# Attention block and whitening in one kernel: what stands between the last tile of y and the first whitened tile

### What is the reference?

```python
theta = x @ w_theta                      # 32 channels
phi = maxpool2x2(x @ w_phi)              # 32 channels, 1024 positions per image
g = maxpool2x2(x @ w_g)                  # 128 channels
y = sigma * (softmax(theta @ phi.T) @ g) @ w_out + x

f = y_flat - mean(y_flat)                # 256 x n, n = 65536
ff = f @ f.T / (n - 1)
ff = (1 - 1e-3) * ff + 1e-3 * eye(256)
L = cholesky(ff, lower=True)
out = (solve_triangular(L, eye(256)) @ f) * gamma + beta
```

### What does the change do?

There are five parts. (1) Three Newton turns in place of four, and the guard is 1e-8 in place of 1e-9. (2) GpSimd adds the four rows of the running sum down to one, VectorE does the same for the last y tile, and TensorE sums each over the partitions with one matmul in place of eight. (3) The fold, with its bias, is done in the summary, ahead of the branch; behind the branch it is repeated only with the elimination. (4) The first whitening tile is transposed during the last two turns of the second half, in place of filler matmuls, and split ahead of the branch. (5) ScalarE takes one square root of a constant ahead of its wait for the sums. In the whitening, the products of tile 0 now come first, then the transposes of tile 1.

```diff
-NEWTON_STEPS = 4
-SETTLED = 1e-9
+NEWTON_STEPS = 3
+SETTLED = 1e-8
...
-                    pe.wait_ge(s_ysum, 16 * last)
-                    for j in range(NC):
-                        pe.matmul(ps_st[0:1, 0, 0:C], ones[:, 0:1], y_sum[:, j, :], start=(j == 0), stop=False)
-                    for j in range(NC):
-                        sums = pe.matmul(ps_st[0:1, 0, 0:C], ones[:, 0:1], y_val[:, last % 3, j, :], start=False,
-                                         stop=(j == NC - 1))
-                    sums.then_inc(f_sum, 1)
+                    pe.wait_ge(f_early, 2)
+                    pe.matmul(ps_st[0:1, 0, 0:C], ones[:, 0:1], y_sum[:, 0, :], start=True, stop=False)
+                    pe.wait_ge(f_late, 1)
+                    pe.matmul(ps_st[0:1, 0, 0:C], ones[:, 0:1], late_sum, start=False, stop=True).then_inc(f_sum, 1)
...
+                    dve.tensor_reduce(late_sum, y_val[:, last % 3, :, :].rearrange("p j c -> p c j"), AX.X, ALU.add
+                                      ).then_inc(f_late, 1)
...
                     pool.wait_ge(s_ysum, 16 * (tiles - 1))
+                    pool.tensor_tensor(y_sum[:, 0:2, :], y_sum[:, 0:2, :], y_sum[:, 2:4, :], ALU.add).then_inc(f_early, 1)
+                    pool.wait_ge(f_early, 1)
+                    pool.tensor_tensor(y_sum[:, 0, :], y_sum[:, 0, :], y_sum[:, 1, :], ALU.add).then_inc(f_early, 1)
...
                     pe.matmul(ps_st[:, 1, 0:P], wT, product, start=True, stop=True).then_inc(p_error, 1)
-                    keep_busy(4)
+                    if half == 1 and i >= NEWTON_STEPS - 2:
+                        b = i - NEWTON_STEPS + 2
+                        pe.wait_ge(landed[0], 16)
+                        for j in range(NC):
+                            last = pe.transpose(acc[:, b * NT + j * P:b * NT + (j + 1) * P],
+                                                y_slots[0][:, j, b * P:(b + 1) * P], ident[:, :])
+                        if b == 1:
+                            last.then_inc(w_turn, 1)
+                    else:
+                        keep_busy(4, half)
...
                     pe.matmul(bank[0], wT, x_mat[:, :], start=True, stop=True).then_inc(p_w10, 1)
+                    pe.wait_ge(f_fold, 3)
+                    for k in range(3):
+                        last = pe.transpose(ps_oy[:, 1, k * P:(k + 1) * P], wg[:, k, :], ident[:, :])
+                    last.then_inc(p_fold, 1)
+                    keep_busy(4, half)
                     pe.wait_ge(f_settled, 2)
...
+                    pe.wait_ge(f_fold, 4)
+                    pe.matmul(ps_oy[:, 0, 0:1], wgT[:, 0, :], mean[:, 0:1], start=True, stop=True)
+                    pe.matmul(ps_oy[:, 0, 1:2], wgT[:, 1, :], mean[:, 0:1], start=True, stop=False)
+                    pe.matmul(ps_oy[:, 0, 1:2], wgT[:, 2, :], mean[:, 1:2], start=False, stop=True).then_inc(p_bias, 1)
+                    keep_busy(8, half)
...
+                else:
+                    dve.wait_ge(p_w10, 1)
+                    dve.tensor_scalar(w_10[:, :], bank[0], -1.0, None, ALU.mult).then_inc(f_a, 1)
+                    dve.tensor_scalar(wg[:, 0, :], w_inv[:, 0, :], gam[:, 0:1], None, ALU.mult).then_inc(f_fold, 1)
+                    dve.wait_ge(f_w, 2 * NEWTON_STEPS + 2)
+                    dve.tensor_scalar(wg[:, 2, :], w_inv[:, 1, :], gam[:, 1:2], None, ALU.mult).then_inc(f_fold, 1)
+                    dve.wait_ge(f_a, 5)
+                    dve.tensor_scalar(wg[:, 1, :], w_10[:, :], gam[:, 1:2], None, ALU.mult).then_inc(f_fold, 1)
                 dve.tensor_tensor(off, ps_st[:, 1, 0:P], ident[:, :], ALU.subtract).then_inc(f_off, 1)
...
+            dve.wait_ge(p_fold, 1)
+            dve.tensor_copy(wgT[:, :, :], ps_oy[:, 1, 0:3 * P].rearrange("p (k c) -> p k c", k=3)).then_inc(f_fold, 1)
             dve.wait_ge(p_rows, 1)
...
+            dve.wait_ge(f_fold, 4)
+            dve.tensor_copy(wgT_hi[:, :, :], wgT[:, :, :]).then_inc(f_fold, 1)
+            dve.wait_ge(f_fold, 5)
+            dve.tensor_tensor(wgT_lo[:, :, :], wgT[:, :, :], wgT_hi[:, :, :].bitcast(F32), ALU.subtract
+                              ).then_inc(f_fold, 1)
+            dve.wait_ge(p_bias, 1)
+            dve.scalar_tensor_tensor(bias[:, :], ps_oy[:, 0, 0:2], -1.0, bet[:, :], ALU.mult, ALU.add
+                                     ).then_inc(f_bias, 1)
+            dve.wait_ge(w_hi, 1)
+            dve.tensor_tensor(x_lo[:, 0, :, :], acc.rearrange("p (a n) -> p a n", a=CC),
+                              x_hi[:, 0, :, :].bitcast(F32), ALU.subtract).then_inc(w_lo, 1)
 
         def summary_scalar(act):
 
+            act.activation(mult[:, 0:1], ones[:, 0:1], ACT.Sqrt).then_inc(f_ready, 1)
             act.wait_ge(f_sum, 1)
...
+            act.wait_ge(w_turn, 1)
+            act.copy(x_hi[:, 0, :, :], ps_scores[:, 0, :].rearrange("p (a n) -> p a n", a=CC)).then_inc(w_hi, 1)
...
         with nc.If(rows < P):
             eliminate(nc, sem("s_elim"), a_mat, elim, diag, rinv, mult, dcol, below, ident,
                       w_inv, w_invT, b_mat, x_mat, w_10, ps_st, ps_oy)
-        fold(nc, sem("s_fold"), w_inv, w_10, wg, wgT, wgT_hi, wgT_lo, gam, bet, mean, bias, ident, ps_st, ps_oy)
+            fold(nc, sem("s_fold"), w_inv, w_10, wg, wgT, wgT_hi, wgT_lo, gam, bet, mean, bias, ident, ps_st, ps_oy)
...
             def body(n, first):
                 for k in range(SLOTS):
+                    if first and k < 2:
+                        if k == 1:
+                            product(n, 0, first)
+                            turn(n, 1)
+                        continue
                     turn(n, k)
-                    if not (first and k == 0):
-                        product(n, k - 1, first)
+                    product(n, k - 1, first)
```

More of the change, by code:

```diff
@@ L781, in _ @@
                     last = tiles - 1
-                    acc, room = (ps_scores[:, (len(items) + k) % 2, :] for k in range(2))
+                    acc, room = ps_scores[:, 0, :], ps_scores[:, 1, :]
                     pe.transpose(ps_st[:, 1, 0:P], below[:, :], ident[:, :]).then_inc(p_below, 1)
@@ L1064, in _ @@
                                           ).then_inc(f_ylo, 1)
+                    dve.tensor_reduce(late_sum, y_val[:, last % 3, :, :].rearrange("p j c -> p c j"), AX.X, ALU.add
+                                      ).then_inc(f_late, 1)
                     moments_done = sum(kind == "moments" for _step, kind, _k in items)
                     dve.wait_ge(s_momadd, moments_done)
-                    summary_vector(dve, *(ps_scores[:, (len(items) + k) % 2, :] for k in range(2)))
+                    summary_vector(dve, ps_scores[:, 0, :], ps_scores[:, 1, :])
                 @block.gpsimd
@@ L1144, in attention_whitening_kernel @@
         minus_total = more[:, 6, :]
+        late_sum = more[:, 8:8 + CC, :].rearrange("p k c -> p (k c)")
         rinv = sb("rinv", [P, 1])
@@ L1171, in attention_whitening_kernel @@
         f_mom = sem("f_mom")
+        f_early = sem("f_early")
+        f_late = sem("f_late")
+        f_ready = sem("f_ready")
         f_sum = sem("f_sum")
@@ L1197, in attention_whitening_kernel, with keep_busy @@
         p_rows = sem("p_rows")
+        f_fold = sem("f_fold")
+        f_bias = sem("f_bias")
+        p_fold = sem("p_fold")
+        p_bias = sem("p_bias")
+        w_turn = sem("w_turn")
+        w_hi = sem("w_hi")
+        w_lo = sem("w_lo")
         def summary_tensor(pe, acc, room):
-            def keep_busy(count):
+            def keep_busy(count, half=0):
+                place = (acc if half == 0 else room)[:, NT:NT + P]
                 for _ in range(count):
-                    pe.matmul(acc[:, NT:NT + P], w_g_hi[:, 0, :], w_g_lo[:, 0, :], start=True, stop=True)
+                    pe.matmul(place, w_g_hi[:, 0, :], w_g_lo[:, 0, :], start=True, stop=True)
             bank = (room[:, 0:P], room[:, NT:NT + P], acc[:, 0:P])
@@ L1239, in summary_tensor @@
                     pe.matmul(ps_oy[:, 0, 0:P], step_T, w, start=True, stop=True).then_inc(p_w, 1)
-                    keep_busy(2)
+                    keep_busy(2, half)
                 pe.wait_ge(f_wT, (NEWTON_STEPS + 1) * (half + 1))
@@ L1253, in summary_tensor @@
                     pe.matmul(bank[0], wT, x_mat[:, :], start=True, stop=True).then_inc(p_w10, 1)
+                    pe.wait_ge(f_fold, 3)
+                    for k in range(3):
+                        last = pe.transpose(ps_oy[:, 1, k * P:(k + 1) * P], wg[:, k, :], ident[:, :])
+                    last.then_inc(p_fold, 1)
+                    keep_busy(4, half)
                     pe.wait_ge(f_settled, 2)
-                    pe.matmul(bank[1][0:1, 0:1], settled[:, 2:3], ones[:, 0:1], start=True,
+                    pe.matmul(bank[0][0:1, 0:1], settled[:, 2:3], ones[:, 0:1], start=True,
                               stop=True).then_inc(p_rows, 1)
+                    pe.wait_ge(f_fold, 4)
[3 more added lines that the diff above has]
+                    keep_busy(8, half)
```

(20 more changed lines are left out.)

### What did one profiled run look like?

One profiled execution on the slowest core, in us unless ns is written; L12 is line 12 of the kernel. 1 busy time (PEld: TensorE's weight loads), 2 busy tenths in 40 slices (PEclk: granted clock), 3 DMA queues, 4 the chain that ended last, 5 costly groups with the idle time before them and its releaser, 6 DMA issues. The chain is left out here.

```text
span 2570.0 us, 36882 instructions
## 1 busy us (share of the span) xinstructions
PE 2502.9 (97%) x11256; PEld 1890.6 (74%) x11256; DVE 1954.7 (76%) x2612; ACT 1712.9 (67%) x2974; POOL 1376.4 (54%) x1163
## 2 busy tenths in 40 slices
PE   6999999999999999999999999999999998999998
PEld 4777777777777777777777777777777776888887
DVE  6778787878787878787878787878777874666665
ACT  5677776776767676767777676767676761555555
POOL 4666566666666666666666666666565551111111
PEclk8999999999999999999999999999999999999999
DMA  3344444454545454545444444444544444999995
GB/s 128 100 133 124 131 126 132 133 132 130 135 111 143 114 142 120 141 124 139 126 127 133 124 129 128 127 138 116 149 116 124 105 127 165 328 357 355 355 356 209
DMA packets 191932, 406.84 MB, mean 158 GB/s; under 512 B 89232, under 2 KB 93456, under 8 KB 191760
## 3 DMA queue, kind: packets, MB, share of 16 engines
q1 hardware_dynamic: 155040, 271.07, 33.3%
q0 software_dynamic: 36720, 133.71, 20.4%
HBM read 201.66 MB, written 134.22 MB: 131 GB/s over the span
## 5 line engine op out<-in xcount | busy, mean ns | idle before, releaser
L842 ACT ACTIVATE e_val<-ps_st 128x512 f32<-128x512 f32 x1024 | 594.4, 596 | 370.0 <-PE ps_st L715 368.4
L834 ACT ACTIVATE dump<-ps_scores,neg_max 128x1024 bf16<-128x1024 f32 x503 | 560.0, 1113 | 242.4 <-DVE neg_max L950 239.9
L950 DVE TENSOR_REDUCE neg_max<-ps_scores 128x1 fp32r<-128x1024 f32 x503 | 613.6, 1220 | 101.6 <-PE ps_scores L678 99.5
L1091 POOL TENSOR_TENSOR e_lo<-e_val,e_hi 128x512 fp32r<-128x512 f32 x256 | 329.9, 1289 | 394.7 <-ACT e_hi L851 249.3
L744 PE MATMUL ps_oy<-e_val,g_val 128*128 128x512 f32 x1024 | 524.2, 593 | 0.0
L715 PE MATMUL ps_st<-theta,phi 97*128 97x512 f32 x1024 | 470.7, 460 | 10.5 <-PEq L233 5.7
L1086 POOL CAST e_hi<-e_val 128x512 fp32r<-128x512 f32 x384 | 263.3, 686 | 241.0 <-ACT e_val L842 131.5
L678 PE MATMUL ps_scores<-phi,theta 96*128 96x512 f32 x1006 | 379.5, 458 | 11.7 <-DVE g_pool L918 11.7
L1103 POOL TENSOR_TENSOR y_split<-y_val,y_split 128x1024 fp32r<-128x1024 f32 x127 | 310.9, 2448 | 91.0 <-DVE y_split L1005 91.0
L1073 POOL TENSOR_TENSOR x_lo<-x_raw,x_hi 128x1024 fp32r<-128x1024 f32 x118 | 295.2, 2501 | 61.7 <-ACT x_hi L809 61.7
L678 PEld LDWEIGHTS ps_scores<-phi,theta 96*128 96x128 f32 x1006 | 186.0, 190 | 148.9 <-issue 122.8
(11 more groups left out here) (228 smaller groups left out, 4826.8 us busy)
## 6 DMA issues: line engine op xcount, KB each, us to landing
x_nat<-in_xN SPq DMA_DIRECT2D x128, 512.0 KB, 5.1
y_sum<-y_val POOLq DMA_DIRECT2D x127, 512.0 KB, 5.5
y_spill<-y_val SPq DMA_DIRECT2D x127, 512.0 KB, 3.3
x_raw<-in_xT SPq DMA_DIRECT2D x122, 512.0 KB, 5.6
theta<-y_spill SPq DMA_DIRECT2D x64, 512.0 KB, 6.3
y_split<-y_spill SPq DMA_DIRECT2D x64, 512.0 KB, 6.4
out<-y_val POOLq DMA_DIRECT2D x64, 512.0 KB, 6.1
out<-x_nat POOLq DMA_DIRECT2D x64, 512.0 KB, 6.0
```

What stands on the lines that cost most here:

```text
L834: act.activation(dump[:, k % 2, :], half_of("chunk", k), ACT.Exp, bias=neg_max[:, t % TURNS, j:j + 1].bitcast(F32), accum_out=total[:, t % ...
L842: act.activation(e_val[:, q % RING, :], ps_st[:, q % 2, :], ACT.Exp).then_inc(s_e, 1)
L950: dve.tensor_reduce(neg_max[:, t % TURNS, j:j + 1], half_of("chunk", k), AX.X, ALU.max, negate=True).then_inc(s_max, 1)
L1091: pool.tensor_tensor(e_lo[:, splits(q) % SPLIT_RING, :], e_val[:, q % RING, :], e_hi[:, splits(q) % SPLIT_RING, :].bitcast(F32), ALU.subtr ...
```

### What were the times without the change?

| | before |
|---|---|
| median of 3 runs, us | 2572.21 (2570.41 to 2573.1) |
| profiled execution, its own time, us | 2571.67 |
| profiled execution, span, us | 2570.0 |
| TensorE busy, share of the span | 97% |
| VectorE, ScalarE, GpSimd busy | 76%, 67%, 54% |
| mean granted TensorE clock | 0.994 |
| granted clock from 2160 to 2176 us, 2176 to 2190, 2190 to 2500 | 0.99, 0.65, 1.00 |
| TensorE busy from 2190 to 2500 us | 310.0 of 310.0 us |
| DMA engines busy from 2190 to 2500 us | 1.00, 353 GB/s |
| high part of a whitening tile (ScalarE, L1590) | 1.02 us |
| low part of a whitening tile (VectorE, L1614) | 1.24 us |
| subtraction of 128x512 on GpSimd (L1091), mean | 1.29 us |
| accumulating store of a y tile, issue to landing, median | 5.5 us, the last one issued at 2131.09 |

### What happened to the run time?

New time over old: 0.9969, so close to no change.

The changed kernel takes 2564.71 us, the median of 7 runs (2561.95 to 2567.32); the kernel before took 2573.10 us beside it, also over 7 runs (2570.41 to 2575.44). The ratio is 0.9969 with a 95% interval of 0.9959 to 0.9978, so it is faster by 8.0 us by the ratio (5.7 to 10.6 by its interval). The forecast was 2563.6 us, in a range of 2559.8 to 2567.6. The profiled execution took 2563.73 us, with a span of 2562.1 us.

A forecast was written before the change was run, and what follows sets the result against it. Bound by one serial chain (sums of y, Newton turns, guard, branch, fold, first tile) before gapless whitening on TensorE; savings of 2.2 + 5.2 + 1.2 = 8.6 us give 2563.6 us, range 2559.8 to 2567.6.

The forecast's parts named there:

- the two Newton turns: Serial chain, both halves: one turn lasts 2.61 us, so two turns less save 5.2 us.
- the sums of y: Before the covariance: sixteen narrow matmuls taking 3.55 us become two, so the covariance starts 2.2 us earlier.
- GpSimd's additions: In the sums: estimated at 1.9 us after the accumulating store lands near 2137, ending at about 2139.5.
- The new end: Guard's result to whitening: first product about 5.4 us earlier, much given back, about 1.2 us left.
- half clock: First product behind the branch: TensorE idles over the branch, so the product costs some 1.8 us more.
- the second tile: Whitening: turned only behind the first product, so its two splits (1.02 and 1.24 us) are exposed, about 2.4 us.
- What was put ahead of the branch: Fold, bias and first tile's low part stand ahead of the block's end, which comes about 4.2 us later.
- The other side: Guard after three turns: a row stays above it, 256 serial pivots run, some 2880 us; 7% kept for it.
- the clock survive the branch: TensorE's clock over the branch: if it survives, the time is about 2561.5 us.

### Why the forecast of 8.6 us less came close to the 8.0 measured, and which term of it was off

**Main cause: the two Newton turns.** The forecast took 2.61 us for a turn, once in each half and always on the chain, 5.2 us in all. With three turns and the new guard as the only edit the kernel was 4.6 us faster (ratio 0.9982, 0.9973 to 0.9992), and in its trace the way from the first covariance product to the last Newton update fell from 29.49 to 24.23 us, by 5.26, exactly as in the changed kernel. That is two thirds of the 8.0 us.

**The mis-sized term: the sums of y.** The forecast had the covariance start 2.2 us earlier, by replacing TensorE's narrow matmuls for the sums of y (3.55 us), with GpSimd's additions as the last thing waited for. From the end of the stream it came only 1.24 us earlier. The narrow matmuls were sixteen instructions in eight calls, and the two calls that remain are four instructions, 0.59 us a call, not two. The additions did end at 2139.36, near the 2139.5 forecast, but not by the sizes given: a start near 2137 and 1.9 us of work come to 2138.9, and in the trace they started at 2136.43 and lasted 2.9 us. The step that failed is another: two costs on VectorE were put at nothing. GpSimd's additions ran while VectorE made the low parts of the last tile, which then took 2.38 us instead of 1.42; with the additions removed they took 1.42 again. And VectorE's own reduction of that tile, 1024 elements a partition, read at a stride of 1 KB, was never priced: it takes 1.93 us, and 1.95 with GpSimd idle. The reduction starts behind the low parts and ended at 2140.62. TensorE's last sum waited for it, and so did VectorE's addition of the last moments, which the covariance needs as well; they ended at 2141.27 and 2141.23. With low parts of 1.42 us the reduction would have ended near 2139.7 (an estimate from these rows), 0.2 us behind the 2139.5, so most of the missing 1.0 us is the slowed low parts. A reduction of as many elements in the stream averages 1.22 us, reading adjacent elements of PSUM. Whether the stride makes the difference was not tried. The two costs are not removable by putting GpSimd's work back on TensorE: with its four calls the covariance started only 0.05 us earlier.

On the overlap the Trainium skill, in "GPSIMD Engine Reference", in the table of "Specifications" and under "Key points", has GpSimd share its SBUF interfaces with VectorE, with contention when a VectorE instruction has two SBUF inputs. The low part is such a subtraction of two SBUF tensors, and the trace agrees: 0.96 us longer beside GpSimd. The reduction, with one input, was not slower where it overlapped GpSimd for 0.7 us (1.93 us, and 1.95 alone).

**The new end: the mechanism as given, the size less sure.** The forecast had the first product start 5.4 us earlier by moving the fold and the first tile ahead of the branch, give back 1.8 us through half clock and 2.4 us through the second tile, and keep 1.2. Measured from the last Newton update, the first product came 5.6 us earlier (9.63 us against 15.22), the products took 3.72 us instead of 2.1 (1.6 given back), and the second tile's first product came 3.24 us behind them instead of 0.87 (2.4 given back): 1.6 us were kept. Inside, two smaller terms missed in opposite ways. What was put ahead of the branch lengthened the way to it by 3.4 us, not 4.2: the bias cost the chain almost nothing, as its products ran on TensorE (2168.59 to 2169.42) beside VectorE's splits of the weights. And the branch took 4.4 us from VectorE's last instruction to TensorE's first, where the forecast used the 3.85 us from VectorE's last to VectorE's first. That these two nearly cancel is luck. The first tile's transposes, put in place of filler matmuls in the last two Newton turns, cost the turns nothing: the way from the covariance to the last update was 24.23 us with them and without. With the second tile transposed ahead of the first products, the way from the branch to the second tile's product fell from 6.96 to 5.25 us, which shows that the exposed splits were a cost of the new order.

**What is less certain than it looked.** The 1.6 us compares two executions in which the clock came back at nearly the same point of the work, 3.0 us after TensorE began on the first tile behind the branch (its transposes in the old end, its products in the new). This moment is not fixed by the instructions: two executions of one kernel, with three turns and the old end, needed 20.70 and 18.59 us from the last Newton update to the second tile's product, and the difference lies wholly behind the start of the first tile's transposes, where the first had the full clock after 8.9 us and the second after 3.0. They were on two chips; what sets the moment stays open. With the new end it took 16.59, 16.87 and, without GpSimd's additions, 19.13 us; with the old end 18.17, 18.59, 20.13 and 20.70. Where the two ends had the clock back about equally soon, the new one is ahead by 1.6 and 1.7 us (16.59 against 18.17, 16.87 against 18.59). Whether the new end also changes how long the half clock lasts, these few executions do not show. By ratios the new end is not resolved: the kernel before with the new sums, three turns and the early square root gave 0.9974 (0.9964 to 0.9985), the whole change 0.9969 (0.9959 to 0.9978).

**The square root moved ahead was worth nothing.** The forecast gave it no term, rightly. In the kernel before, ScalarE loaded its table while the covariance was being made and then stood idle for 0.86 us until VectorE's reciprocal came (ScalarE's timeline):

```profile
2142.87 1.28 ACT L1339 ACT_TABLE_LOAD   x1
2145.02 0.20 ACT L1339 ACTIVATE dcol<-dcol 128x1 f32<-128x1 f32 x1 [0.86 <-DVE dcol L1279]
```

From the first covariance product to this square root are 2.63 us in both kernels.

**How close, and why.** Read from the two timelines, the change saves 1.24, 5.26 and 1.58 us where 2.2, 5.2 and 1.2 were forecast: the sums fell 1.0 us short, and the end gave 0.4 more, so the total came closer than its terms.

**The other side did not happen.** The forecast kept 7% for a guard that fails and an elimination of about 300 us. No profile shows the elimination: on these inputs three turns left the residual below 1e-8. Nor did the clock survive the branch, for which the forecast had about 2561.5 us (2561.8 by its own term of 1.8).

### What carries over to other kernels?

Price a serial chain by its repeated link: the turn's 2.61 us, read off two starts in the timeline, gave two thirds of the result to within 0.1 us. Where work is moved off the busy engine, price it on the engine that receives it and look at what that engine does just then: sixteen narrow matmul instructions became four, and an unpriced reduction behind a slowed subtraction took nearly half of the expected 2.2 us back. When the first item of a pipeline is done early, see what the second waits for; moving one tile ahead of a branch exposed the next one's splits, which took back 2.4 us of what the move gave, and with the second tile's transposes called ahead of the first tile's products the chain was 1.7 us shorter. And look whether the thing moved was waited for at all: the table load of the square root was not.

### What did the runs show of the hardware?

TensorE's granted clock fell from 2.4 to 1.2 GHz around the branch in every profile, but neither end of it was fixed. In the kernel before it was low from 2175.6 to 2185.8; its last matmul before the gap had ended at 2173.5. In the change it was low from 2171.3 to 2178.2. Without GpSimd's additions it fell at 2168.2, ahead of the branch and among spaced transposes and fillers, so that the bias matmuls already ran at half clock, and came back only at 2181.8. In one execution of three turns alone it was low from 2170.0 to 2187.1, in another from 2169.1 to 2179.4. The return lay 3.0 to 8.9 us after TensorE began the first tile's transposes or products behind the branch. Much of the 4 to 8 us between runs of one kernel may be this, and the rest the stream, whose end moved between 2128.5 and 2132.9 in the profiles. For every run the mean granted clock is on record, and in the changed kernel it goes with the time: 0.995 at 2561.95 us, 0.994 at 2563.46 to 2564.71, 0.993 at 2565.15 to 2567.32. In 21 runs of the kernel before it does so only loosely (0.994 at 2569.66 to 2573.39, 0.992 at 2570.96 to 2576.88). A mean lower by 0.001 is 5.1 us more at half clock in such a span (an estimate: 0.001 of 2562 us, divided by the half that is missing). But six runs of the variant with the second tile turned first all had 0.994 and spread from 2558.01 to 2564.80 us, so the clock is not all of it, and where in the span the slow microseconds lie, a mean does not tell.

The Trainium skill, in "TensorE: Matmul & The Clock Gate" under "What's actually happening", says that how many matmuls run at the slow clock varies between runs of one kernel. The trace agrees: of the first tile's nine products all ran at half clock in one execution and none in the other, with the same instructions.
